# One HBM tensor for ctx and all weights, with a row pitch of 372 KB, in a gated cross-attention block

### What is the reference?

```python
def fake_quant(x, scale, zp):                       # 8 bit, rounded
    q = jnp.clip(jnp.round(x / scale + zp), 0.0, 255.0)
    return (q - zp) * scale

# x [2,512,1024] f32, ctx [2,1024,1024] f32, gate_t and up_t [3584,1024], down_t [1024,3584] int32 in -1..1
q1, q2 = fake_quant(layernorm(x), ...), fake_quant(ctx, ...)
x = x + tanh(g_xattn[0]) * (q1 @ q2)
h = layernorm(x)
gate = h @ (gate_t * gate_s[:, None]).T
up = h @ (up_t * up_s[:, None]).T
hidden = silu(gate) * up
x = x + tanh(g_ffn[0]) * (hidden @ (down_t * down_s[:, None]).T)
```

### What was edited?

ctx, gate_up and the three down blocks are put one behind the other in each partition's row of a single int32 tensor, in the order in which the kernel reads them, and 1,024 words of zeros that are never read end the row. The row is 372 KB long. The pieces, their sizes, their order, the staging slots and all semaphores stay. ctx is now typed int32 in HBM with the same bits, so both sides of its transfer are int32. Every core still has a copy of its own.

```diff
@@ -32,6 +32,7 @@
 STAGE = 9
 RING = 16
 LAG = 2
+ROW_PAD = 1024
 
 
 DOWN_BLOCKS = ((0, 512, 4), (512, 384, 4), (896, 128, 14))
@@ -51,9 +52,9 @@
     return pieces
 
 
-def flamingo_block(nc, x, ctx_in, gate_up, down, down_s, out, out_turned):
+def flamingo_block(nc, x, stream, down_s, out, out_turned):
     H = down_s.shape[1]
-    FT = gate_up.shape[1]
+    FT = (x.shape[1] - H - 7) // 2
     KT = H // P
     X_ROW = H + 2 * FT + 7
     GROUPS = FT // GROUP
@@ -72,12 +73,13 @@
         b, _, _, tiles = DOWN[p - FT]
         return tiles * DOWN_BLOCKS[b][1]
 
+    piece_first = [CTX_SLOTS * 2 * H]
+    for p in range(PIECES):
+        piece_first.append(piece_first[p] + piece_words(p))
+    assert tuple(stream.shape) == (P, piece_first[PIECES] + ROW_PAD)
+
     def piece_source(p):
-        if p < FT:
-            return gate_up[:, p, :]
-        b, j, first, tiles = DOWN[p - FT]
-        width = DOWN_BLOCKS[b][1]
-        return down[b][:, j, first * width:(first + tiles) * width]
+        return stream[:, piece_first[p]:piece_first[p + 1]]
 
     with ExitStack() as stack:
         def sb(name, shape, dt):
@@ -202,7 +204,7 @@
         def _(sp):
             sp.dma_start(x_row[:, :], x).then_inc(x_in, 16)
             for s in range(CTX_SLOTS):
-                sp.dma_start(stage[:, s, :].bitcast(F32), ctx_in[:, s, :]).then_inc(ctx_arrived[s], 16)
+                sp.dma_start(stage[:, s, :], stream[:, s * 2 * H:(s + 1) * 2 * H]).then_inc(ctx_arrived[s], 16)
             sp.dma_start(down_row[:, :], down_s).then_inc(down_row_in, 16)
 
             for p in range(PIECES):
@@ -639,26 +641,26 @@
         cols = down_t.T[:, first:first + width]
         return cols.reshape(FT // nf, nf, P, width).transpose(2, 0, 1, 3).reshape(P, FT // nf, nf * width)
 
-    shared = {
-        "gate_up": np.concatenate([by_tile(gate_t), by_tile(up_t)], axis=2).reshape(FT, P, 2 * KT * P)
-                          .transpose(1, 0, 2),
-        "down_s": get["L0_ffn_down_s"].reshape(1, H),
-    }
+    gate_up = np.concatenate([by_tile(gate_t), by_tile(up_t)], axis=2).reshape(FT, P, 2 * KT * P)
+    weights = [gate_up.transpose(1, 0, 2).reshape(P, FT * 2 * KT * P)]
+    weights += [by_block(*block).reshape(P, FT * block[1]) for block in DOWN_BLOCKS]
+    weights.append(np.zeros((P, ROW_PAD), np.int32))
+    shared = {"down_s": get["L0_ffn_down_s"].reshape(1, H)}
     scalars = np.concatenate([get[n] for n in (
         "L0_xattn_x1_scale", "L0_xattn_x1_zp", "L0_xattn_x2_scale", "L0_xattn_x2_zp", "g_xattn", "g_ffn")])
     per_row = np.concatenate([get[f"L0_ffn_{n}_s"].reshape(FT, P).T for n in ("gate", "up")]
                              + [np.broadcast_to(scalars, (P, scalars.size)),
                                 get["L0_ffn_down_s"][H - P:].reshape(P, 1)], axis=1)
-    for b, block in enumerate(DOWN_BLOCKS):
-        shared[f"down{b}"] = by_block(*block)
     tokens = x.reshape(CORES, P, H)
 
-    def ctx_slots(c):
-
-        return c.reshape(KT // 2, 2, P, H).transpose(2, 0, 1, 3).reshape(P, KT // 2, 2 * H)
+    def stream(c):
+
+        rows = c.reshape(KT, P, H).transpose(1, 0, 2).reshape(P, KT * H)
+        return np.concatenate([np.ascontiguousarray(rows).view(np.int32)] + weights, axis=1)
 
     per_batch = CORES // B
-    cores = [{"x": np.concatenate([tokens[c], per_row], axis=1), "ctx": ctx_slots(ctx[c // per_batch]), **shared}
+    streams = [stream(ctx[b]) for b in range(B)]
+    cores = [{"x": np.concatenate([tokens[c], per_row], axis=1), "stream": streams[c // per_batch], **shared}
              for c in range(CORES)]
     cores = [{f"in_{k}": np.ascontiguousarray(v) for k, v in core.items()} for core in cores]
 
@@ -667,9 +669,7 @@
             for k, v in cores[0].items()}
     out = nc.dram_tensor("out", [P, H - P], F32, kind="ExternalOutput").ap()
     out_turned = nc.dram_tensor("out_turned", [P, P], F32, kind="ExternalOutput").ap()
-    flamingo_block(nc, args["in_x"], args["in_ctx"], args["in_gate_up"],
-                   [args[f"in_down{b}"] for b in range(len(DOWN_BLOCKS))],
-                   args["in_down_s"], out, out_turned)
+    flamingo_block(nc, args["in_x"], args["in_stream"], args["in_down_s"], out, out_turned)
     results = run_bass_kernel_spmd(nc, cores, core_ids=list(range(CORES))).results
     done = [np.concatenate([results[c]["out"], results[c]["out_turned"].T], axis=1) for c in range(CORES)]
     return np.concatenate(done).reshape(B, S, H)
```

### Where does the old version spend its time?

How to read it: one execution, slowest core, us unless ns; L and a number is a source line. 1 busy time by engine, 2 the same in 40 slices (tenths; PEclk the granted TensorE clock), 3 DMA queues, 4 the chain that set the end, 5 groups by cost and what they waited for, 6 DMA issues and landing times.

```text
span 155.2 us, 2013 instructions; the slowest of 8 cores (152.8 to 155.2 us)
## 1 busy us (share of the span) xinstructions
PE 93.8 (60%) x673; PEld 61.9 (40%) x673; DVE 89.3 (58%) x207; ACT 79.8 (51%) x117; POOL 5.0 (3%) x12
## 2 busy tenths in 40 slices
PE   0000599117999996565576457644757466757863
PEld 0000334005888885453464346433422122323342
DVE  0287899888999955537456375364644411432342
ACT  3039998228188855436455465355534432433441
POOL 2000030000000000000000000000000000020020
PEclk9999999855899999999999999999999999999999
DMA  3999999999999999999999999999999999999991
GB/s 111 244 296 331 311 344 346 344 329 348 334 344 338 329 340 331 346 329 346 338 340 342 319 336 348 336 315 321 342 346 338 348 341 326 344 322 318 312 332 35
DMA packets 8651, 49.44 MB, mean 318 GB/s; under 512 B 961, under 2 KB 1601, under 8 KB 3650
## 3 DMA queue, kind: packets, MB, share of 16 engines
q1 hardware_dynamic: 8642, 49.32, 94.8%
HBM read 48.80 MB, written 0.52 MB: 318 GB/s over the span
## 4 chain that ended last, share of the span: by engine, by line
DMA 72%; PE 12%; ACT 8%; DVE 4%; issue 2%; SPq 0%; DVEq 0%; ACTq 0%
DMA stage<-in_down 36%; DMA stage<-in_gate_up 30%; PE ps L261 6%; DMA stage<-in_ctx 6%; ACT w L341 3%; PE ps L290 3%; ACT stage L324 2%; PE ps L271 1%; PE ps L315 1%; DVE x_row L572 1%; DVE stats L424 1%; ACT a_q L356 1%; ACT xq L351 1%; ACT aT L361 1%; PE ps L250 1%
## 5 line engine op out<-in xcount | busy, mean ns | idle before, releaser
L341 ACT CAST w<-stage 128x1024 f16<-128x1024 int32 (+5 forms) x52 | 45.5, 880 | 47.3 <-DMA stage<-in_down 24.0
L290 PE MATMUL ps<-xT,w 128*128 128x256 f16 x448 | 53.1, 277 | 20.8 <-ACT w L341 20.0
L470 DVE CAST w<-stage 128x1024 f16<-128x1024 int32 (+5 forms) x52 | 30.7, 591 | 52.1 <-DMA stage<-in_down 27.0
L290 PEld LDWEIGHTS ps<-xT,w 128*128 128x128 f16 x448 | 43.1, 99 | 30.9 <-ACT w L341 13.8
L315 PE MATMUL ps<-w,hid 128*128 128x512 f16 (+1 forms) x112 | 23.8, 354 | 12.8 <-DVE w L470 11.6
L315 PEld LDWEIGHTS ps<-w,hid 128*128 128x128 f16 x112 | 9.7, 98 | 26.9 <-DVE w L470 18.1
L396 ACT ACTIVATE silu<-gate,gs_eff 128x128 f32<-128x128 f32 x28 | 9.7, 393 | 6.4 <-DVE gate L483 6.3
L324 ACT ACTIVATE stage<-stage,x_row,der 128x1024 f32<-128x1024 f32 x8 | 9.5, 1230 | 3.2 <-DMA stage<-in_ctx 3.2
L250 PE MATMUL ps<-ident,a_q 128*128 128x128 f16 x8 | 1.0, 308 | 16.1 <-ACT a_q L356 16.1
L261 PE MATMUL ps<-w,aT 128*128 128x512 f16 x32 | 9.4, 468 | 1.2 <-ACT aT L361 1.2
L483 DVE TENSOR_REDUCE up<-ps 128x256 f32<-128x512 f32 x14 | 9.6, 684 | 0.6 <-PE ps L290 0.4
(11 more groups left out here) (69 smaller groups left out, 41.9 us busy)
## 6 DMA issues: line engine op xcount, KB each, us to landing
stage<-in_gate_up SPq DMA_DIRECT2D x28, 1024.0 KB, 23.6
stage<-in_down SPq DMA_DIRECT2D x7, 1024.0 KB, 27.6
stage<-in_ctx SPq DMA_DIRECT2D x4, 1024.0 KB, 13.2
stage<-in_down SPq DMA_DIRECT2D x5, 768.0 KB, 24.7
stage<-in_down SPq DMA_DIRECT2D x4, 384.0 KB, 18.3
stage<-in_down SPq DMA_DIRECT2D x5, 256.0 KB, 8.0
x_row<-in_x SPq DMA_DIRECT2D x1, 543.5 KB, 6.0
stage<-in_down SPq DMA_DIRECT2D x2, 192.0 KB, 10.2
```

The source lines that it names most:

```text
L290: mm = pe.matmul(ps[:, bank + a, j * 2 * P:(j + 1) * 2 * P], weights[:, a, k, :], xT[:, k, :, :].rearrange("p m c -> p (m c)"), start=(k = ...
L341: nc.scalar.copy(w16[:, p % RING, mine], stage[:, (p + CTX_SLOTS) % STAGE, mine]).then_inc(act_cast, 1)
L470: V.tensor_copy(w16[:, p % RING, mine], stage[:, (p + CTX_SLOTS) % STAGE, mine]).then_inc(dve_cast, 1)
```

### What were the times without the change?

| What | Value |
|---|---|
| Median of three runs | 157.65 us |
| Time of the profiled execution | 157.33 us |
| Its span on the slowest core | 155.2 us |
| Spans of the eight cores | 152.8 to 155.2 us |
| Mean granted TensorE clock | 0.956 to 0.967 |
| PE, VectorE, ScalarE busy | 60%, 58%, 51% |
| Bytes moved, mean rate | 49.44 MB, 318 GB/s |

### Faster or slower?

Change in run time: +9.1%.

The kernel takes 172.23 us (median of 7 runs, 171.83 to 172.93) against 157.65 us: 1.0914 times the time before, 95% interval 1.0887 to 1.0941. It is 14.6 us slower, far outside the forecast range of 154.6 to 159.2 us.

The account below looks back on a forecast made before the run. The prediction took the transfers to bound the kernel from start to end: 49.44 MB less some 7 MB at 337 GB/s take 126 us, moved 0.6 us by half a per cent of rate. It forecast 157.0 us, range 154.6 to 159.2.

Parts of the forecast that it names:

- What bounds the kernel: Whole kernel: transfers bound it from start to end, DMA share 0.98 to 1.00 from 8 to 140 us; only rate matters.
- What the change removes: Whole stream: no byte, transfer or wait removed, pieces stay contiguous; only the step between partitions moves, so a small effect.
- The step that failed: gate_up and down stretches: a factor of four to five in the step goes with about 2% of rate.
- term for the changed rate: Steady part of the stream, 126 us at 337 GB/s: half a per cent of rate either way moves it 0.6 us.
- slow case: Whole stream: 128 rows spread over 48.8 MB served worse, 2% of rate lost, 2.6 us, for 160.2 us.

### Why was the prediction wrong?

**The main cause.** Rows that lie 372 KB apart make the loads of cores that stream together slower. In a slow pair the whole stream ran at 275 to 314 GB/s instead of 317 to 343. The 40.4 MB that passed from 20 to 140 us before, at 337 GB/s on average, take 132 us at the 306 GB/s of the slow core: 12.1 us more. The 3.8 MB that passed from 8 to 20 us, at 275 instead of 317 GB/s, add 1.8 us. By this estimate from the windows the lower rate makes 13.9 of the 14.6 us. It is shown from both sides. With only the 4 KB of padding taken out (pitch 368 KB) the kernel took 158.06 us instead of 172.23. With the old tensors and gate_up alone put at a pitch of 372 KB it took 167.3 us beside 157.31 of the kernel before, and only the gate_up stretch was slow (about 302 GB/s, against 337 in the down stretch of the same run). On a single core this last kernel read gate_up at 417 to 420 GB/s at 372 KB, as at 228 KB.

**What bounds the kernel: right.** The prediction said that the loads set the end all along and only the rate can move it. That is what happened: the waits for loads in the chain that ended last grew from 112 to 131 us, and the rest of it didn't grow.

**What the change removes: right, and it misled.** The prediction said that no byte, transfer or wait goes. That is so: 49.44 MB in 8,651 packets before and after. From that and from the even rates before it took a small effect. The number and size of packets don't say how long each takes: in a slow pair their mean went from 391 to 428 ns for 8 KB at an equal median of 309 ns.

**The step that failed.** The prediction argued that between pitches of 224, 56, 42 and 14 KB the rate differs by about 2%, so a sixth pitch will differ as little. That takes the rate for a smooth function of the pitch. The runs show that it isn't: 368, 376 and 380 KB cost at most 0.4% in this layout, 228 KB in gate_up 0.1%, and 372 KB costs 9%. Its term for the changed rate, half a per cent of 126 us or 0.6 us either way, came out at about 13.9 us to the slow side. Five pitches without trouble tell nothing about another one; the forecast had no mechanism for the rate at 372 KB, and its range of 154.6 to 159.2 us didn't even hold the 160.2 us of its own slow case.

**The way to the other side.** The prediction's slow case, that rows spread over 48.8 MB are served worse, named the right side with a wrong reason and size, 2.6 us. The spread is nearly harmless (at 368 KB, 48.2 MB, it costs 0.4%); the real loss is over five times as large.

**What was not asked: who shares the memory.** The prediction looked at one core's stream. The maximum over eight cores hides that a pair is hit or spared. 17 of 28 pairs in seven launches were slow, each launch had at least one, so the time hardly varied (171.83 to 172.93 us) though single pairs jumped between 157 and 169 us.

**A padding rule, and its limit.** The Trainium skill ("DMA: Bandwidth & Descriptors", section "Latency and other measured facts") tells of slow copies from HBM to HBM at row pitches of large powers of two and advises to pad the pitch by a few KiB, and says itself that its mechanism, channels of the HBM hit in lock-step, is not verified. Neither 368 nor 372 KB is a power of two, so no run here tests what it says of those; but here the 4 KB of padding made the loss. The Trainium skill ("HBM Reference", section "Specifications (TRN2)") says that the two cores of a domain share its bandwidth, about 425 GB/s alone and about 358 each together. The runs agree in kind: 417 to 420 GB/s for one core, 317 to 343 each with all eight before the change.

**Still open.** Which property of 372 KB does it is not known. An odd multiple of 4 KB (228 and 380 KB are fine), width (368, 376 and 380 are fine) and one tensor (old pitches in one tensor: 157.51 us) are excluded. The pitch wasn't told apart from the size of the tensor either: in both kernels with the loss it is 128 rows of 372 KB, 48.8 MB, and no run had a tensor of that size with another pitch. Nor is it shown what draws the lot of a pair: where its buffers lie, or how far apart its cores start, would both fit; and with gate_up alone at 372 KB all 16 pairs of four launches were slow, which neither explains by itself. That cores meet in pairs is read from the spans; a run on exactly two cores wasn't made. On the chip of the single-core runs 372 KB was never run on all cores.

### What carries over to other kernels?

For a kernel bound by loads on all cores, the row pitch of the HBM layout is a parameter to be timed with all cores running: one value among harmless neighbours cost 9%, and a run on one core (417 to 420 GB/s at 372 as at 228 KB) showed nothing of it. Look at the spans of all cores, pair by pair, before explaining a loss; a pair that is spared shows what the others lost. Give a change of memory layout a wide range, and don't read "same bytes, same packets" as "same rate".

### What did the runs show of the hardware that was not expected?

- 4 KB more or less in the pitch, never read: 158.06 us at 368 KB, 172.23 at 372 KB, and 1.0032 and 1.0007 times the kernel before at 376 and 380 KB.
- Each pair of cores was hit or spared as a whole, and anew in each launch: 168.0 to 170.8 us in 17 of 28 cases, 156.4 to 158.0 in the others. The median packet of 8 KB took 309 ns in both; the 90th percentile was 813 ns in a hit core and 621 in a spared one.
- A core by itself streamed at 417 to 420 GB/s, with all eight at 317 to 343 GB/s, and the kernel took 126.7 us by itself.
- The granted TensorE clock fell to 0.81 in cores 2 to 7 of the changed kernel's profiled run for long stretches, and cores 4 and 5, with means of 0.824 and 0.823, still ended first. Their pair took 156.4 us and another spared pair, at 0.836, 158.0 us; the spared pairs at 0.954 to 0.967 took 156.5 to 157.8 us. Under this stream the lower clock cost a microsecond at most.
- Launching on core numbers 0, 2, 4 and 6 gave a profile with cores 0 to 3, at rates of cores that stream together (292 to 304 GB/s from 33 to 60 us, 340 to 345 from 120 to 140 us).
